# Causal linear attention: one masked triangle of 128 tokens per chunk, scores computed a chunk ahead, k projected ahead of q

**Profiler page.** One profiled execution on the slowest core, in us unless ns is written; L12 is line 12 of the kernel. 1 busy time (PEld: TensorE's weight loads), 2 busy tenths in 40 slices (PEclk: granted clock), 3 DMA queues, 4 the chain that ended last, 5 costly groups with the idle time before them and its releaser, 6 DMA issues. The chain is left out here.

```text
span 534.8 us, 12718 instructions
## 1 busy us (share of the span) xinstructions
PE 491.7 (92%) x4315; PEld 395.7 (74%) x4315; DVE 399.2 (75%) x1110; ACT 323.0 (60%) x710; POOL 306.2 (57%) x419
## 2 busy tenths in 40 slices
PE   7899999999999797799999899999999999999994
PEld 6788888888888574577777677777677777777783
DVE  4467587687686776786797897797887886888685
ACT  4555675675672235457757757757757757756553
POOL 6946264364374113376577676676676676657563
PEclk9999999999999679999999999999999999999998
DMA  5700000000000000000000000000000000000001
GB/s 136 178 23 19 5 22 9 17 21 3 4 3 2 0 2 1 2 0 0 2 2 1 20 1 2 20 2 0 20 2 2 20 0 2 21 1 1 21 0 40
DMA packets 15077, 8.36 MB, mean 16 GB/s; under 512 B 1603, under 2 KB 15014, under 8 KB 15014
## 3 DMA queue, kind: packets, MB, share of 16 engines
q1 hardware_dynamic: 15014, 7.56, 5.4%
HBM read 5.46 MB, written 2.10 MB: 14 GB/s over the span
## 5 line engine op out<-in xcount | busy, mean ns | idle before, releaser
L1041 POOL TENSOR_TENSOR hid_lo<-hid,hid_hi 128x512 fp32r<-128x512 f32 (+1 forms) x111 | 143.8, 1296 | 97.1 <-ACT hid_hi L732 93.9
L1546 DVE TENSOR_TENSOR gu<-bank0to,w_bc 128x512 f32<-128x512 f32 x88 | 60.7, 689 | 31.5 <-PE bank0to L1672 29.7
L1668 PE MATMUL bank0to<-x3T_hi,w_hi 128*128 128x512 f32 (+1 forms) x192 | 78.5, 409 | 0.0
L1672 PE MATMUL bank0to<-x3T_lo,w_hi 128*128 128x512 f32 (+1 forms) x192 | 75.9, 395 | 0.1
L1669 PE MATMUL bank0to<-x3T_hi,w_lo 128*128 128x512 f32 (+1 forms) x192 | 75.7, 394 | 0.0
L732 ACT ACTIVATE hid_hi<-hid 128x512 fp32r<-128x512 f32 (+1 forms) x112 | 69.9, 624 | 7.3 <-DVE hid L1554 6.0
L1150 DVE TENSOR_TENSOR scores<-bank0to,causal_half 128x768 f32<-128x768 f32 x32 | 30.6, 957 | 42.5 <-PE bank0to L1742 42.4
L1550 DVE TENSOR_TENSOR hid<-gu,bank0to 128x512 f32<-128x512 f32 x64 | 44.0, 688 | 20.5 <-ACT bank0to L721 18.8
L721 ACT ACTIVATE bank0to<-bank0to 128x512 f32<-128x512 f32 x64 | 37.6, 587 | 29.5 <-PE bank0to L1672 29.4
L1668 PE MATMUL bank<-hid_hi,w_hi 128*128 128x512 f32 (+1 forms) x112 | 44.8, 400 | 0.0
L1672 PE MATMUL bank<-hid_lo,w_hi 128*128 128x512 f32 (+1 forms) x112 | 44.4, 396 | 0.1
(11 more groups left out here) (264 smaller groups left out, 1194.6 us busy)
## 6 DMA issues: line engine op xcount, KB each, us to landing
x_cur<-in_L_attn_x_dram SPq DMA_DIRECT2D x8, 256.0 KB, 2.8
out_dram<-x SPq DMA_DIRECT2D x7, 256.0 KB, 2.3
w_ff<-in_L_ffn_W_dram SPq DMA_DIRECT2D x2, 704.0 KB, 6.1
w_ff<-in_L_ffn_W_dram SPq DMA_DIRECT2D x8, 88.0 KB, 4.7
w_ff<-in_L_ffn_Ws_dram SPq DMA_DIRECT2D x2, 176.0 KB, 6.8
w_nat<-in_L_attn_W_dram SPq DMA_DIRECT2D x1, 256.0 KB, 3.4
out_dram<-x SPq DMA_DIRECT2D x2, 128.0 KB, 1.8
w_raw<-in_L_ffn_weight_int_dram SPq DMA_DIRECT2D x1, 128.0 KB, 4.2
```

The costliest lines, as they stand in the source:

```text
L1041: nc.gpsimd.tensor_tensor(hid_lo[b][0:m], hid[b][0:m], hid_hi[b][0:m].bitcast(F32), ALU.subtract)\
L1546: nc.vector.tensor_tensor(gu[j % 2][:], ps_u[j % 2][:], w_bc[p][:], ALU.mult)\
L1668: nc.tensor.matmul(o, w1, x_hi, start=first, stop=False)
L1672: return nc.tensor.matmul(o, w1, x_lo, start=False, stop=last)
```

**Old kernel.**

| what | before |
|---|---|
| time, median of 3 runs | 537.06 us (536.48 to 537.79) |
| the profiled execution: its time, its span | 536.67 us, 534.8 us |
| granted TensorE clock over the span | 0.983 |
| busy over the span: TensorE, VectorE, ScalarE, GpSimd | 92%, 75%, 60%, 57% |
| busy from 120 to 140 us: TensorE, VectorE, ScalarE, GpSimd | 19.75, 14.68, 12.50, 9.01 of 20 us |
| busy TensorE, five stretches of 20 us from 60 to 160 us | 19.10, 19.34, 19.33, 19.75, 19.34 us |
| start of sums_turned, chunks n = 0, 1, 2, 3 of one tile and n = 0 of the next | 119.96, 125.59, 130.52, 135.32, 140.41 us |
| start to start of projection products of 512 columns (L1669, L1672) | 125.12, 125.35 us |
| VectorE, mean of one: y_attn L1193, its statistics L1197, kv_own L1160 (two per chunk) | 281, 294, 294 ns |
| VectorE, mean of one: kT L1129, qT L1119 | 692, 692 ns |
| VectorE, mean of one: minimum on exp_k L1124, on exp_q L1114 | 1509, 417 ns |
| ScalarE, mean of one: exp_k L509, numT L544, k_first L519 | 597, 384, 577 ns |

**Task.**

```python
phi_q = elu(x @ Wq.T) + 1          # elu(v) + 1 = exp(min(v, 0)) + max(v, 0)
phi_k = elu(x @ Wk.T) + 1
V = x @ Wv.T
for each chunk of 128 tokens:      # S, z: sums over all chunks before, per head
    A = (phi_q @ phi_k.T) * tril   # 128 x 128 per head
    num = A @ V + phi_q @ S
    den = A.sum(-1) + phi_q @ z + 1e-5
    out = num / den
    S += phi_k.T @ V;  z += phi_k.sum(0)
y = concat(out) @ Wo.T + bo
x = layernorm(x + y)
```

**Patch.** The triangle is no longer cut in two: the scores of a chunk cover its 128 keys, in four blocks of 32 keys with spans of 128, 96, 64 and 32 columns (320 columns for each quad). The running sum over the first half, its product with q and the k_first product and copy go. scores has two buffers, and TensorE computes the scores of chunk c + 1 ahead of attend of chunk c. k is projected before q (k at the end of chunk n = 0, q at the end of n = 1). exp(min(v, 0)) is computed on ScalarE as exp(-relu(-v)), in two passes, where before ScalarE took exp(v) and VectorE its minimum with 1. On VectorE add_state moves ahead of normalise, and front_k follows keep_values.

```diff
@@ -67,10 +67,9 @@
 
 
         ident = sb("ident", [P, P])
-        HALF = CHUNK // 2
-        SCORES = 2 * (HALF + 32)
-        causal = sb("causal", [P, HALF])
-        causal_half = sb("causal_half", [P, SCORES])
+        SCORES = sum(CHUNK - 32 * b for b in range(4))
+        causal = sb("causal", [P, CHUNK])
+        causal_spans = sb("causal_spans", [P, SCORES])
         head_of = sb("head_of", [P, QUADS, 4])
         head_of_2 = sb("head_of_2", [P, QUADS, 4])
         in_quad = sb("in_quad", [P, 4])
@@ -125,14 +124,13 @@
 
         k_heads = [sb1(f"k_heads{p}", [P, 4 * SUB, 4, 32]) for p in range(2)]
         k_tok = [sb1(f"k_tok{p}", [P, SUB, P]) for p in range(2)]
-        k_first = [sb1(f"k_first{p}", [P, SUB, P]) for p in range(2)]
         v_tok = [sb1(f"v_tok{p}", [P, SUB, HEADS, DV]) for p in range(2)]
 
         v_own = [sb1(f"v_own{p}", [P, SUB, 4 * QUADS, 4, DV]) for p in range(2)]
 
-        scores = sb1("scores", [P, QUADS, SCORES])
+        scores = [sb1(f"scores{n}", [P, QUADS, SCORES]) for n in range(2)]
         state = sb1("state", [P, 3, QUADS, 64])
-        kv_own = sb1("kv_own", [P, 2, QUADS, 64])
+        kv_own = sb1("kv_own", [P, QUADS, QV])
         numT = sb1("numT", [64 + QV, 2 * CHUNK])
         den = sb1("den", [P, HEADS])
         rden = sb1("rden", [P, HEADS])
@@ -211,7 +209,7 @@
         ps_scores = banks[:].rearrange("p (g c) -> p g c", g=QUADS)[:, :, 0:SCORES]
         ps_proj = pb[5]
         ps_numT = pb[6][:, 0:2 * CHUNK]
-        ps_kv = pb[4][:, 0:2 * HEADS * DV].rearrange("p (h c) -> p h c", h=2)
+        ps_kv = pb[4][:, 0:HEADS * DV]
         ps_num = pb[7][:, 0:4 * 64]
         ps_attnT = pb[7][:, 256:256 + P]
         ps_wo = pb[7][:, 384:384 + P]
...
@@ -356,9 +354,10 @@
         def bank_k(t):
             return pb[4] if t == 0 else ps_proj
 
-        def spans(h):
-
-            return (2 * h, SCORES // 2 * h, HALF), (2 * h + 1, SCORES // 2 * h + HALF, 32)
+        SPANS = []
+
+        for b in range(4):
+            SPANS.append((sum(size for _, size in SPANS), CHUNK - 32 * b))
 
         block = ctx.enter_context(nc.Block())
 
@@ -483,7 +482,7 @@
                 act.wait_ge(s["v_ps"], t)
                 act.wait_ge(s["xTlo_ready"], t)
                 nc.scalar.activation(xT[:], ps_proj[:], ACT.Copy).then_inc(s["xT_ready"], 1)
-                act.wait_ge(s["k_ps"], t)
+                act.wait_ge(s["q_ps"], t)
                 nc.scalar.activation(xT_hi[:], ps_proj[:], ACT.Copy).then_inc(s["xThi_ready"], 1)
 
             def front_v(t, p):
@@ -501,22 +500,22 @@
             def front_q(t):
                 act.wait_ge(s["q_ps"], t + 1)
                 act.wait_ge(s["q_ready"], t)
-                nc.scalar.activation(exp_q[:], ps_proj[:], ACT.Exp).then_inc(s["expq_ready"], 1)
+                nc.scalar.activation(exp_q[:], ps_proj[:], ACT.Relu, scale=-1.0).then_inc(s["expq_min"], 1)
+                act.wait_ge(s["expq_min"], t + 1)
+                nc.scalar.activation(exp_q[:], exp_q[:], ACT.Exp, scale=-1.0).then_inc(s["expq_ready"], 1)
 
             def front_k(t):
                 act.wait_ge(s["k_ps"], t + 1)
                 act.wait_ge(s["k_ready"], t)
-                nc.scalar.activation(exp_k[:], bank_k(t)[:], ACT.Exp).then_inc(s["expk_ready"], 1)
+                nc.scalar.activation(exp_k[:], bank_k(t)[:], ACT.Relu, scale=-1.0).then_inc(s["expk_min"], 1)
+                act.wait_ge(s["expk_min"], t + 1)
+                nc.scalar.activation(exp_k[:], exp_k[:], ACT.Exp, scale=-1.0).then_inc(s["expk_ready"], 1)
 
             def front_ktok(t, p):
                 act.wait_ge(s["ktok_ps"], t + 1)
                 if t > 1:
                     act.wait_ge(s["kv_ps"], SUB * (t - 1))
-                else:
-                    act.wait_ge(s["kfirst_zero"], p + 1)
                 nc.scalar.activation(k_tok[p][:].rearrange("p s d -> p (s d)"), ps_proj[:], ACT.Copy)\
-                  .then_inc(s["ktok_ready"], 1)
-                nc.scalar.activation(k_first[p][0:HALF].rearrange("p s d -> p (s d)"), ps_proj[0:HALF, :], ACT.Copy)\
                   .then_inc(s["ktok_ready"], 1)
 
             def own_values(t, p, b):
@@ -524,7 +523,7 @@
                 if b == 0:
                     act.wait_ge(s["v_ready"], t + 1)
                     if t > 1:
-                        act.wait_ge(s["attn_num_ps"], 2 * SUB * (t - 1))
+                        act.wait_ge(s["attn_num_ps"], SUB * (t - 1))
                     else:
                         act.wait_ge(s["vown_set"], 5 * (p + 1))
                 for r in range(4):
@@ -539,7 +538,7 @@
                 nc.scalar.activation(attnT[:], ps_attnT, ACT.Copy).then_inc(s["attnT_ready"], 1)
 
             def chunk_sums(c):
-                act.wait_ge(s["state_used"], c + 1)
+                act.wait_ge(s["attn_num_ps"], c + 1)
                 act.wait_ge(s["num_turned"], c)
                 nc.scalar.activation(numT[:], ps_numT[0:64 + QV], ACT.Copy).then_inc(s["numT_ready"], 1)
 
@@ -554,21 +553,21 @@
                 more = t + 1 < NT
                 for n in range(SUB):
                     c = SUB * t + n
-                    chunk_sums(c)
+                    if n == 1 and more:
+                        front_k(t + 1)
+                    if n == 2 and more:
+                        front_q(t + 1)
+                    if n == 3 and more:
+                        front_ktok(t + 1, 1 - p)
                     if c > 0:
                         chunk_turned(c - 1)
                     if n == 0 and more:
                         front_v(t + 1, 1 - p)
-                        front_q(t + 1)
-                        own_values(t + 1, 1 - p, 0)
-                    if n == 1 and more:
-                        front_k(t + 1)
-                        own_values(t + 1, 1 - p, 1)
-                    if n == 2 and more:
-                        own_values(t + 1, 1 - p, 2)
-                        front_ktok(t + 1, 1 - p)
                     if n == 3 and t + 2 < NT:
                         front_x(t + 2)
+                    chunk_sums(c)
+                    if n < 3 and more:
+                        own_values(t + 1, 1 - p, n)
                     if n == 3 and more:
                         own_values(t + 1, 1 - p, 3)
                     if n > 1 and t > 0:
...
@@ -1111,8 +1107,6 @@
             def front_q(t, p):
 
                 dve.wait_ge(s["expq_ready"], t + 1)
-                nc.vector.tensor_scalar(exp_q[:], exp_q[:], 1.0, None, ALU.min).then_inc(s["expq_min"], 1)
-                dve.wait_ge(s["expq_min"], t + 1)
                 if t > 1:
                     dve.wait_ge(s["state_used"], SUB * (t - 1))
                     dve.wait_ge(s["score_ps"], SUB * (t - 1))
@@ -1121,8 +1115,6 @@
 
             def front_k(t, p):
                 dve.wait_ge(s["expk_ready"], t + 1)
-                nc.vector.tensor_scalar(exp_k[:], exp_k[:], 1.0, None, ALU.min).then_inc(s["expk_min"], 1)
-                dve.wait_ge(s["expk_min"], t + 1)
                 if t > 1:
                     dve.wait_ge(s["kheads_p"], 4 * (t - 1))
                     dve.wait_ge(s["ktok_ps"], t - 1)
@@ -1136,37 +1128,32 @@
                     nc.vector.tensor_scalar(k_heads[0][:, :, r, :], kT[0][:].rearrange("p (q j) -> p q j", j=32),
                                             in_quad[:, r:r + 1], None, ALU.mult).then_inc(s["kheads_p"], 1)
 
-            def causal_spans():
+            def mask_spans():
                 dve.wait_ge(s["span_set"], 4)
-                for h in range(2):
-                    for _, at, span in spans(h):
-                        nc.vector.tensor_copy(causal_half[:, at:at + span], causal[:, 0:span]).then_inc(s["causal_set"], 1)
+                for at, span in SPANS:
+                    nc.vector.tensor_copy(causal_spans[:, at:at + span], causal[:, 0:span]).then_inc(s["causal_set"], 1)
                 dve.wait_ge(s["causal_set"], 4)
 
             def mask(c):
                 dve.wait_ge(s["score_ps"], c + 1)
-                if c > 0:
-                    dve.wait_ge(s["attn_num_ps"], 2 * c)
-                nc.vector.tensor_tensor(scores[:], ps_scores, causal_half[:].unsqueeze(1).to_broadcast([P, QUADS, SCORES]),
-                                        ALU.mult).then_inc(s["masked"], 1)
+                if c > 1:
+                    dve.wait_ge(s["attn_num_ps"], c - 1)
+                nc.vector.tensor_tensor(scores[c % 2][:], ps_scores,
+                                        causal_spans[:].unsqueeze(1).to_broadcast([P, QUADS, SCORES]), ALU.mult).then_inc(s["masked"], 1)
 
             def keep_values(c):
 
                 dve.wait_ge(s["kv_ps"], c + 1)
-                if c > 0:
-                    dve.wait_ge(s["state_used"], c)
-                    dve.wait_ge(s["state_ready"], c)
-                for h in range(2):
-                    nc.vector.tensor_tensor(kv_own[:, h, :, 0:QV].rearrange("p g (r d) -> p g r d", r=4),
```

(148 more changed lines are left out.)

**After the run.** The kernel needs nearly the same time, 0.28% more.

| | before | after |
|---|---|---|
| time, median of 20 runs | 537.04 us (535.58 to 537.79) | 537.99 us (535.89 to 540.21) |
| ratio, 95% interval | | 1.0028 (1.0015 to 1.0040): slower |
| the profiled execution: its time, its span | 536.67 us, 534.8 us | 537.66 us, 535.9 us |
| attention stage on TensorE, from the first state product to the first transpose of x_all | 17.59 to 184.03: 166.4 us | 16.55 to 184.77: 168.2 us |
| busy from 120 to 140 us: TensorE, VectorE | 19.75, 14.68 us | 18.05, 14.18 us |

What follows compares the result with a forecast made beforehand. The prediction took TensorE to pace the attention stage and summed products -7.7, waits for y_attn -3.5, numT copy +1 and q's projection wait +8.4 to -1.8 us: 535.3 us, in a range of 528 to 543.

Steps and rivals of the forecast that it cites:

- the wait before q's projection: TensorE waits for kT, made on VectorE after y_attn, its statistics and keep_values: about 1.2 us in each of 7 tiles, +8.4 us.
- the products: TensorE's matmul work in the attention stage: net -0.24 us per chunk, -7.7 us over 32 chunks.
- relu and exp on ScalarE: VectorE's two minima go, off the path, and ScalarE's extra pass is hidden: no time counted.
- products per chunk: first half's sums, k_first: On TensorE, the first half's sums with q and the k_first product go: 0.40 and 0.24 us less per chunk.
- attend and scores, 1280 columns for 768: Added columns on TensorE cost at most 0.7 us more per chunk, nothing if neighbouring blocks overlap; 0.4 taken.
- waits for y_attn: Masking runs beside attend and stays hidden, so most of TensorE's 4.8 us of waits for y_attn go: -3.5 us.
- other small waits: In the attention stage the sums' copy to numT has little behind it now: +1 us.
- What bounds the stage: TensorE sets the pace of the attention stage, busy in 96.9 of 100 us, so its work and waits are counted.
- The sum: All terms for the kernel: -7.7 - 3.5 + 1 + 8.4 = -1.8 us, giving 535.3 us.
- the chance of 0.48 for faster: Whole kernel: chance 0.48 for faster, 0.14 for within 0.2%, 0.38 for slower.
- The slow case of the forecast: Added columns cost full time, 0.3 us more per chunk, with q's wait whole: about 542 us; no separate chance given.
- The clock: TensorE's granted clock: the prediction has no term for it and gives it no size.

**Why the prediction of 535.3 us was wrong: the wait before q's projection took more than it was given, and the products saved less.**

The main cause of the outcome is one wait. The changed kernel projects k before q through one PSUM bank, so q's projection has to wait until VectorE has read the bank for kT; and VectorE computes kT only behind the mask, y_attn, its statistics and keep_values. TensorE stands still for 1.3 to 1.5 us in each of 7 tiles. With that one VectorE instruction moved ahead of the mask, and nothing else changed, the kernel took 528.3 us in place of 538.0, and 1.65% less than before the change. All other parts together are thus worth almost 9 us, and the wait took them back. The last 1 us, by which the changed kernel is slower, is no larger than what the granted clock does to either kernel from run to run (see below). With kT ahead of the mask but the triangle in two halves as before, the kernel took 537.7 us, no different from the kernel before. So the new order, even with kT early and relu and exp on ScalarE, gained nothing by itself, and the one triangle on top of it gained about 9 us, of which up to about 3 us can be the clock. One triangle in the old order was not tested.

The steps of the prediction, by TensorE's times from start to start in the attention stage:

| step | forecast | measured |
|---|---|---|
| products per chunk: first half's sums, k_first | -0.40, -0.24 us | -0.40, -0.25 us |
| attend and scores, 1280 columns for 768 | +0.4 us for both | attend 0.85 to 1.29 us, scores 1.02 and 1.02 us: +0.44 (+0.46 as a mean over the stage) |
| all products over the stage | -7.7 us | -14.2 (first half), -7.8 (k_first), +13.6 (attend), +1.2 (scores), +1.9 (attn's transpose): -5.3 us |
| waits for y_attn | -3.5 us | 6.6 to 3.0 us: -3.6 |
| other small waits (said: numT; found: k_tok, attn) | +1 us | +1.6 and +1.7 us |
| new wait before q's projection, 7 tiles | +8.4 us | 9.1 us idle, and 1.7 us more around key_values ahead of it: +10.8 us |
| not named: kT's transposes (-1.2), state product, waits for xT_lo and attnT, and smaller ones | 0 | -3.4 us |
| the stage | | +1.8 us (166.4 to 168.2), and it begins 1.0 us earlier |

- **What bounds the stage.** Said: TensorE, so its products and waits add up. Right: when the wait of 1.5 us per tile was taken away, the stage fell by 10.1 us, and no other wait of TensorE changed by more than 0.5 us.
- **The new wait.** Said: about 1.2 us in each of 7 tiles, from the four VectorE instructions behind out_project. The mechanism was right, and its size is the first step that failed. In the trace kT ends at 132.32 us, 1.95 us behind the start of out_project (130.37 us), and TensorE restarts at 132.38; its last product had begun at 130.70. The forecast added up the four VectorE instructions; they took 1.42 us from the first start to the last end. It left out the 0.53 us from the start of out_project to the start of y_attn (130.90 us). The chunk with the wait takes 6.09 us and without it 4.55, so it costs 1.54 us per tile, 2.4 us more in all than the 8.4 said.
- **The products.** Said: 7.7 us less over the stage, with 0.4 us per chunk for the added columns, between 0 and 0.7. This is the second step that failed: they fell by 5.3 us. The added columns cost 0.46 us per chunk, 2.0 us more over the stage than said, and their two parts were not alike. Attend takes 40 ns a record in place of 27; the pace of the 512-column products, 0.23 us each, gives blocks of 128 and 96 columns 58 and 43 ns, and with 27 ns for the two smaller blocks a mean of 39 (an estimate). Scores pay nothing for the columns: 32 records in 1.02 us with spans of up to 128 columns, as with 64; six of the chunks take 1.22 us, and that is the +1.2. What was put at nothing is attn's transpose: in its new place it takes 0.25 us from start to start in place of 0.19, 1.9 us over 32 chunks. Against these stand 1.5 us more than said from the two products that went.
- **The waits for y_attn.** Said: 3.5 us of the 4.8 us between 60 and 180 us go. They fell to 1.6 us there, and from 6.6 to 3.0 us over the stage: right in size. That masking beside attend is what shortened them was not tested by itself.
- **The small waits.** Said: 1 us, for the sums' copy to numT. Wrong in place and size: TensorE waited 1.6 us more for k_tok and 1.7 us more for attn.
- **The sum.** Said: -1.8 us. In the profiled executions the stage takes 1.8 us longer and ends 0.7 us later (184.77 for 184.03 us). The wait was 2.4 us more than said, the products saved 2.4 us less, the small waits cost 2.3 us more, and 3.4 us came back from groups that the sum did not name: 3.6 us to the slow side, and a small gain became a small loss. A change whose terms of 8 to 11 us cancel to 2 has no sign that can be forecast from terms known to 30%; the chance of 0.48 for faster said as much. The slow case of the forecast was added up wrongly as well: 0.3 us more in each of 32 chunks is 9.6 us, and gives 545 us, not 542, beyond the range that was stated.
- **The clock.** Put at nothing, without a reason. Before the change the granted clock was at a half from 175.8 to 179.2 us and from 182.6 to 192.8 us; after it, from 184.8 to 188.2, 205.2 to 208.7 and 229.1 to 232.5 us. The first of these lies inside the attention stage of the kernel before. There one chunk's product of the state with q takes 1.00 us from start to start in place of 0.53, attend 1.47 in place of 0.85, and the first half's sums 0.73 in place of 0.40:

```profile
175.79 1.07 PE L1759 MATMUL bank<-qT,state 128*100 128x128 f32 x4
176.79 1.55 PE L1786 MATMUL bank<-scores,v_own 128*36 128x64 f32 x32
178.26 0.93 PE L1759 MATMUL bank<-qT,kv_own 128*100 128x64 f32 x4
178.99 0.36 PE L1664 MATMUL bank<-ident,attn 128*128 128x128 f32 x1
```

  In all 4.0 us of the stage's products ran at half clock before the change and none after it, so an estimated 2 us of what the table counts for the changed kernel are the clock and not less work. Behind the stage it goes the other way. The same two products before and after the change, in pairs:

```profile
204.51 0.66 PE L1664 MATMUL bank<-ident,x 128*128 128x128 f32 x4 [1.24 <-ACT x L601]
204.54 0.65 PE L1652 MATMUL bank<-ident,x 128*128 128x128 f32 x4 [1.24 <-ACT x L600]
...
232.44 0.40 PE L1672 MATMUL bank<-hid_lo,w_hi 96*128 96x512 f32 x1
234.37 0.40 PE L1660 MATMUL bank<-hid_lo,w_hi 96*128 96x512 f32 x1
```

  At 204.5 us the two kernels are level. Through the two later stretches at half clock the changed one falls 1.9 us behind, and it ends 1.1 us behind. So in these two executions the loss of 1 us arises behind the stage, with the clock. Over all runs of the changed kernel, those at a mean granted clock of 0.993 took 535.9 to 536.1 us and those at 0.981 to 0.983 took 538.4 to 540.2 us. What sets the place of these stretches was not isolated, and that the forecast missed the sign by so little is partly chance.
- **relu and exp on ScalarE.** Said: the minima that leave VectorE are off the path. In the order before the change they nearly are (536.1 us with that part alone, 0.23% less). In the new order they aren't: with the minima back on VectorE, between keep_values and kT, the kernel took 553 to 562 us in four runs. So the part was not neutral, as was said, but needed by the order it came with.

That scores stream two thirds more columns for no time fits what the Trainium skill says in "TensorE: Matmul & The Clock Gate", Part 3: small products on different row groups of the array run at the same time. The four quads of the scores use four such groups. The same page, under "Wait — 56ns, not 53.3ns?", has a floor of about 25 ns from start to start however few the columns. Attend before the change agrees, with 0.85 us for 32 records, 27 ns each.

**What to carry to other kernels.**

When an engine's products are reordered, look at who frees the bank that the moved product writes, and where that instruction stands in its own engine's order: here one VectorE instruction of 0.68 us, placed behind four others, cost as much as all the rest of the change gained. Ahead of the mask it delays that mask by 0.5 us, and TensorE has other work in the meantime. And if the terms of a forecast cancel, read each gap from the first instruction of the chain to the last one, with the latencies between them, and don't add up busy times only.

**What the runs showed of the hardware.**

- The cost of a TensorE wait isn't in proportion to its length. With the minima back on VectorE, each of the seven waits of 2.05 to 2.73 us for kT was followed by a stretch at half clock, 37.5 us in all; with 8 unused products in each wait there was no such stretch, and the attention stage took 176.5 us in place of 190.7. The changed kernel's seven waits of 1.3 to 1.5 us were followed by none.
- The length of one wait does not settle it. In the kernel before, a wait of 1.12 us that ended at 175.6 us was followed by half clock from 175.8 us. A wait of 1.24 us that ended at 204.5 us was followed by half clock from 205.2 us in the changed kernel and by full clock in the one before. What decides between them was not tested.
- Products on 32 rows of the array kept their mean of 32 ns per record when their widest blocks went from 64 to 128 columns, while the mean of those on 128 rows went from 27 to 40 ns.
- A VectorE minimum over 128x512 in SBUF has no fixed cost: in the kernel before that of exp_q took 0.43 us on average over the stage and that of exp_k 1.21 us, and with the minima put back in the new order they took 0.62 and 0.86 us. What lengthened them was not tested.
